# Values as a sixth integer unit, and rope's second product added by transfers: an attention layer with 4-bit weights

**Profile.** One profiled execution on the slowest core, in us unless ns is written; L12 is line 12 of the kernel. 1 busy time (PEld: TensorE's weight loads), 2 busy tenths in 40 slices (PEclk: granted clock), 3 DMA queues, 4 the chain that ended last, 5 costly groups with the idle time before them and its releaser, 6 DMA issues.

```text
span 1774.0 us, 34787 instructions
## 1 busy us (share of the span) xinstructions
PE 1691.2 (95%) x13270; PEld 933.0 (53%) x13270; DVE 1532.6 (86%) x2590; ACT 1375.9 (78%) x2341; POOL 60.2 (3%) x50
## 2 busy tenths in 40 slices
PE   5779999999999999999999999999999878999989
PEld 4545555555555555555555555555555534555443
DVE  5899999899989998999999899989999888776632
ACT  3658899999999989999898999999989885343410
POOL 0200000000000000000000000000000001111100
PEclk8899999999999999999999999999999998999999
DMA  7430121020102010210121011103023220100001
GB/s 232 142 93 1 49 49 49 1 64 22 49 1 84 13 37 25 61 31 20 37 49 49 1 56 30 49 1 85 2 61 106 73 76 20 72 37 25 37 25 48
DMA packets 118529, 87.02 MB, mean 49 GB/s; under 512 B 11868, under 2 KB 110564, under 8 KB 118372
## 3 DMA queue, kind: packets, MB, share of 16 engines
q1 hardware_dynamic: 117732, 84.73, 15.8%
q10 hardware_dynamic: 640, 0.13, 0.0%
HBM read 76.45 MB, written 8.39 MB: 48 GB/s over the span
## 4 chain that ended last, share of the span: by engine, by line
PE 68%; DVE 21%; issue 5%; DMA 3%; ACT 2%; SPq 1%; DVEq 0%; POOL 0%; ACTq 0%; POOLq 0%
PE pj L1629 9%; PE pj L1631 9%; PE tp L1641 8%; PE sa L1694 5%; PE sa L1986 4%; PE sbk L1986 4%; PE sbk L1694 4%; PE sa L1696 4%; PE sbk L1696 4%; PE cx L1678 3%; DVE y L812 2%; DVE work L751 2%; PE tp L1656 2%; DVE work L739 2%; DVE work L749 2%
## 5 line engine op out<-in xcount | busy, mean ns | idle before, releaser
L1315 ACT ACTIVATE pj<-pj,ratio 128x512 f32<-128x512 f32 x865 | 563.4, 690 | 88.7 <-PE pj L1631 84.3
L1629 PE MATMUL pj<-hid,wts 128*128 128x512 f16 x1024 | 392.3, 383 | 19.9 <-DVE work L751 8.7
L1631 PE MATMUL pj<-hid,wts 128*128 128x512 f16 x1024 | 390.2, 381 | 0.0
L1324 ACT ACTIVATE sbk<-sbk,wts 128x512 f32<-128x512 f32 x384 | 267.2, 696 | 9.1 <-PE sbk L1696 6.4
L1324 ACT ACTIVATE sa<-sa,wts 128x512 f32<-128x512 f32 x384 | 258.7, 674 | 12.1 <-PE sa L1696 8.4
L1641 PEld LDWEIGHTS tp<-wts,hid 128*128 128x128 f16 x3072 | 182.3, 98 | 29.3
L1629 PEld LDWEIGHTS pj<-hid,wts 128*128 128x128 f16 x1024 | 99.7, 97 | 178.0 <-ACT pj L1315 70.5
L1641 PE MATMUL tp<-wts,hid 128*128 128x128 f16 x3072 | 192.4, 219 | 0.0
L1631 PEld LDWEIGHTS pj<-hid,wts 128*128 128x128 f16 x1024 | 100.7, 98 | 79.8 <-issue 0.8
L1315 ACT ACTIVATE ex<-ex,ratio 128x512 f32<-128x512 f32 x193 | 131.4, 681 | 0.8 <-PE ex L1631 0.6
L784 DVE TENSOR_TENSOR work<-work 128x512 f32<-128x512 f32 x160 | 113.1, 707 | 4.4
(11 more groups left out here) (250 smaller groups left out, 2983.6 us busy)
## 6 DMA issues: line engine op xcount, KB each, us to landing
wts<-qo_d SPq DMA_DIRECT2D x64, 256.0 KB, 3.1
y<-x_d SPq DMA_DIRECT2D x7, 2048.0 KB, 8.2
wts<-qq_d SPq DMA_DIRECT2D x35, 256.0 KB, 3.1
int_even<-qq_d SPq DMA_DIRECT2D x29, 256.0 KB, 2.9
out_d<-y SPq DMA_DIRECT2D x11, 512.0 KB, 2.6
work<-qv_d SPq DMA_DIRECT2D x16, 256.0 KB, 6.9
work<-sv_d SPq DMA_DIRECT2D x16, 256.0 KB, 8.0
hid<-wb_d SPq DMA_DIRECT2D x4, 1024.0 KB, 8.9
```

The lines of the kernel that those rows point to most:

```text
L1315: act.activation(unit_bank[u][:, :], unit_bank[u][:, :], ACT.Copy, scale=ratio[:, KT * u + j:KT * u + j + 1]).then_inc(u_scaled[u], 1)
L1324: act.activation(out_bank[t % 2][:, :], out_bank[t % 2][:, :], ACT.Copy, scale=o_ratio[:, REP * t + h:REP * t + h + 1]).then_inc(o_scaled[ ...
L1629: mm(bank[:, :], w_int[:, u, j, :], hid[:, 0, j, CH * c:CH * (c + 1)], start=j == 0, stop=False, skip_group_check=True)
L1631: mm(bank[:, :], w_int[:, u, j, :], hid[:, 1, j, CH * c:CH * (c + 1)], start=False, stop=True, skip_group_check=True).then_inc(u_done[u], 1)
```

**Timings so far.**

- time, median of 3 runs (lowest to highest): 1778.08 us (1774.45 to 1778.12)
- time of the profiled execution: 1776.03 us
- its span: 1774.0 us
- TensorE (PE) busy: 1691.2 us, 95%
- VectorE (DVE) busy: 1532.6 us, 86%
- ScalarE (ACT) busy: 1375.9 us, 78%
- GpSimd (POOL) busy: 60.2 us, 3%
- mean granted TensorE clock: 0.986

**Reference program.**

```python
B, S, H = (32, 64, 1024); NH, NKV, HD = (32, 8, 128); GS = 128; ZERO = 8.0
def _dequant_matmul(x, qw, scales):
    w = (qw.astype(jnp.float32) - ZERO) * jnp.repeat(scales, GS, axis=0)
    return x @ w
q = _dequant_matmul(hidden_states, qw_q, scales_q)   # 4 heads for each of 8 kv heads
k = _dequant_matmul(hidden_states, qw_k, scales_k)
v = _dequant_matmul(hidden_states, qw_v, scales_v)
q = q * cos + rotate_half(q) * sin                   # rotate_half(x) = [-x2, x1]
k = k * cos + rotate_half(k) * sin
scores = einsum('bhqd,bhkd->bhqk', q, k) / sqrt(HD)  # causal mask, softmax
ctx = einsum('bhqk,bhkd->bhqd', attn, v)
return _dequant_matmul(ctx, qw_o, scales_o)
```

**Patch.**

- Values become a sixth unit: integers as weights, feature by token, 8 quanta of two 512-column matmuls in the bank of unit 2, seven rescalings between them. VectorE drains the bank with the last scale into a float32 buffer (v_drain), and in the next step TensorE turns it, four transposes of 128 by 128 in float32 (turn_values). The dequantizing passes of VectorE and ScalarE and the transfers of value weights and scales for them go; two pieces of integers per group come in their place, converted on VectorE as the others are.
- Rope's sine product is one operation over 128 partitions, and two transfers issued by GpSimd add its halves crosswise to the cosine product in SBUF (add_turned), except in the first step's first four units.
- The orders of all three engines within a step are new. Of a step's 42 rescalings of units, 6 are VectorE's and 36 ScalarE's (before, 2 and 33 of 35); of 24 output rescalings, 2 and 22 (before, 0 and 24). Loads are issued by steps instead of in a loop over groups.

```diff
 NU = len(UNITS)
-LANES = ((0, (0, 2, 4)), (4, (1, 3)))
+NI = NU + 1
+LANES = ((0, (0, 2, 4)), (4, (1, 3)), (17, (NU,)))
...
-INT_PIECES = 2 * NU
-INT_BATCHES = ((0, 4), (4, 7), (7, 10))
+INT_PIECES = 2 * NI
+INT_BATCHES = ((0, 4), (4, 8), (8, 12))
...
-        w_v = wts[:, INT_END:V_END].rearrange("p (l k n) -> p l k n", l=2, k=KT)
+        w_int = wts[:, 0:INT_END].rearrange("p (u k n) -> p u k n", u=NI, k=KT)
+        v32 = wts[:, INT_END:V_END].bitcast(f32)
...
-        unit_bank = [pj[0], pj[1], ex, pj[0], pj[1]]
+        unit_bank = [pj[0], pj[1], ex, pj[0], pj[1], ex]
...
+        def added_by_dma(p4, u):
+            return p4 != (0, 0) or u == NU - 1
+        def wait_sum(engine, p4, u):
+            if added_by_dma(p4, u):
+                engine.wait_ge(S["turned_in"], 32 * (upto(p4, NU, u + 1) - (NU - 1)))
+            else:
+                engine.wait_ge(S["rope_sum"], u + 1)
...
+            def add_turned(p4, u):
+                half = HD // 2
+                gp.wait_ge(S["u_read"], upto(p4, NU, u + 1))
+                gp.dma_start(ra[0:half, u % 2, :], rb[half:HD, :], accum_op=ALU.add).then_inc(S["turned_in"], 16)
+                gp.dma_start(ra[half:HD, u % 2, :], rb[0:half, :], accum_op=ALU.add).then_inc(S["turned_in"], 16)
+            def step(p4, ahead):
+                add_turned(p4, NU - 1)
+                for u in range(NU - 1):
+                    add_turned(ahead, u)
...
-            def dequant_scale(g, i):
-                slot = i % 2
-                dve.wait_ge(staged[slot], 32 * g + 32)
-                need(dve, S["w_ready"], PIECES * g + (i - 1))
-                dve.scalar_tensor_tensor(out=w32[:, slot, :], in0=stage[:, slot, 0, :].bitcast(i32), scalar=-8.0,
-                                         in1=stage[:, slot, 1, :], op0=ALU.add, op1=ALU.mult).then_inc(S["dq_scaled"], 1)
-            def dequant_split(g, i):
-                dve.wait_ge(S["dq_hi"], PIECES * g + (i + 1))
-                dve.scalar_tensor_tensor(out=piece_dst(i, 1), in0=w32[:, i % 2, :], scalar=col(S4 + 2),
-                                         in1=piece_dst(i, 0), op0=ALU.mult, op1=ALU.subtract).then_inc(S["w_ready"], 1)
...
-                need(dve, S["rope_sum"], upto(p4, NU, u))
+                if u:
+                    wait_sum(dve, p4, u - 1)
+                elif p4 != (0, 0):
+                    dve.wait_ge(S["turned_in"], 32 * (upto(p4, NU, 0) - (NU - 1)))
+                if added_by_dma(p4, u):
+                    dve.scalar_tensor_tensor(out=b, in0=src, scalar=ratio[:, last:last + 1], in1=tables(sin_t, CB),
+                                             op0=ALU.mult, op1=ALU.mult).then_inc(S["u_read"], 1)
+                    return
...
+            def v_drain(p4):
+                last = KT * NU + KT - 1
+                dve.wait_ge(u_done[NU], upto(p4, KT, KT))
+                need(dve, S["v_turned"], upto(p4, 1, 0))
+                dve.tensor_scalar(v32[:, :], unit_bank[NU][:, :], ratio[:, last:last + 1], None, ALU.mult).then_inc(S["v_drained"], 1)
...
@@ VectorE, step: the new order @@
             def step(p4, ahead, out4, between, pieces):
+                rescale(ahead, 2, 0)
                 rope_cos(p4, 4)
                 rope_sin(p4, 4)
+                between("rope", 4)
+                rescale(ahead, 1, 0)
                 soft_mask(p4, 0)
+                if out4:
+                    add_out(out4, 0)
                 pieces(4)
+                soft_max(p4, 0)
+                rescale(ahead, 2, 3)
+                soft_shift(p4, 0)
+                if out4:
+                    rescale_out(out4, 1, 2)
                 rope_high(p4, 4)
                 rope_split(p4, 4)
                 if out4:
                     add_out(out4, 1)
                 rope_cos(ahead, 0)
                 rope_sin(ahead, 0)
+                soft_mask(p4, 1)
+                pieces(0)
+                soft_max(p4, 1)
                 if out4:
                     add_out(out4, 2)
+                soft_shift(p4, 1)
+                rescale(ahead, 2, 5)
                 rope_cos(ahead, 1)
                 rope_sin(ahead, 1)
                 rope_high(ahead, 0)
                 between("rope", 1)
+                rope_split(ahead, 0)
+                soft_norm(p4, 0)
+                if out4:
+                    add_out(out4, 3)
+                rope_cos(ahead, 2)
+                pieces(1)
+                rope_sin(ahead, 2)
+                rope_high(ahead, 1)
+                between("rope", 2)
+                rope_split(ahead, 1)
+                pt_copy(p4, 0)
+                if out4:
+                    add_out(out4, 4)
+                rescale(ahead, 3, 6)
+                soft_norm(p4, 1)
+                rope_high(ahead, 2)
+                if out4:
+                    add_out(out4, 5)
+                rope_cos(ahead, 3)
                 pt_copy(p4, 1)
+                ctx_lo(p4, 0)
+                rope_sin(ahead, 3)
                 pieces(2)
+                between("rope", 3)
+                rope_split(ahead, 2)
+                rescale(ahead, 5, 5)
+                if out4:
+                    rescale_out(out4, 6, 2)
+                ctx_lo(p4, 1)
                 if out4:
                     add_out(out4, 6)
                     add_out(out4, 7)
                 pieces(3)
+                v_drain(ahead)
+                rope_split(ahead, 3)
                 between("end", 0)
...
-            def dequant_hi(g, i):
-                act.wait_ge(S["dq_scaled"], PIECES * g + (i + 1))
-                need(act, S["v_done"], NC * g)
-                act.activation(piece_dst(i, 0), w32[:, i, :], ACT.Copy, scale=col(S4 + 2)).then_inc(S["dq_hi"], 1)
...
             def v_copy(p4):
-                act.wait_ge(S["v_done"], upto(p4, 1, 1))
+                act.wait_ge(S["v_turned"], upto(p4, 1, 1))
...
-            def value_block(p4, i):
-                g, c = p4
-                if i == 0:
-                    pe.wait_ge(S["w_ready"], g * PIECES + PIECES)
-                    need(pe, S["pt_copied"], upto(p4, 2, 0))
-                for k in range(KT):
-                    for lw, lh in PARTS:
-                        last = mm(shared[:, P * i:P * (i + 1)], hid[:, lw, k, CH * c + P * i:CH * c + P * (i + 1)],
-                                  w_v[:, lh, k, :], start=(k == 0 and (lw, lh) == (0, 0)),
-                                  stop=(k == KT - 1 and (lw, lh) == (1, 0)))
-                if i == CT - 1:
-                    last.then_inc(S["v_done"], 1)
+            def turn_values(p4):
+                pe.wait_ge(S["v_drained"], upto(p4, 1, 1))
+                pe.wait_ge(S["masked"], upto(p4, 2, 2))
+                for i in range(CT):
+                    last = nc.tensor.transpose(shared[:, P * i:P * (i + 1)], v32[:, P * i:P * (i + 1)], id32)
+                last.then_inc(S["v_turned"], 1)
...
             def scores(p4, h):
                 if h == 0:
-                    pe.wait_ge(S["v_read"], upto(p4, 1, 1))
+                    need(pe, S["pt_copied"], upto(p4, 2, 0))
...
@@ TensorE, step: the new order @@
             def step(p4, ahead, out4):
                 quantum(ahead, 0, 0)
+                scores(p4, 0)
+                quantum(ahead, 0, 1)
...
                 scores(p4, 1)
+                quantum(ahead, 1, 5)
...
+                quantum(ahead, 2, 6)
+                turn_values(p4)
...
                 transpose_probs(p4, 0)
+                quantum(ahead, 3, 5)
+                quantum(ahead, 4, 3)
+                quantum(ahead, 5, 0)
...
                 weigh_values(p4, 0)
+                quantum(ahead, 5, 2)
...
                 transpose_probs(p4, 1)
...
+                weigh_values(p4, 1)
+                quantum(ahead, 5, 5)
...
+                quantum(ahead, 4, 7)
                 if out4:
                     out_quantum(out4, 7, 3)
+                quantum(ahead, 5, 7)
...
-                if r >= ROUNDS - CT:
-                    value_block((0, 0), r - (ROUNDS - CT))
+            for u, j in quanta(ROUNDS):
+                quantum((0, 0), u, j)
...
```

More of the change, by code:

```diff
@@ L157, in build @@
         S = {n: sem(n) for n in names.split()}
-        staged = [sem("staged0"), sem("staged1")]
         int_in = [sem("int_in0"), sem("int_in1")]
         wo_in = [sem("wo_in0"), sem("wo_in1")]
-        u_done = [sem(f"u_done{u}") for u in range(NU)]
-        u_scaled = [sem(f"u_scaled{u}") for u in range(NU)]
+        u_done = [sem(f"u_done{u}") for u in range(NI)]
+        u_scaled = [sem(f"u_scaled{u}") for u in range(NI)]
         rope_hi = [sem(f"rope_hi{u}") for u in range(NU)]
@@ L364, in _ @@
             load_x(0)
[L366 to L374, removed]
             def load_wo(g, t):
@@ L383, in load_out_scales @@
                 src = s_o_cols[ds(g * P, P), :]
-                if not isinstance(g, int):
-                    sp.wait_ge(S["o_step"], g * 3)
+                need(sp, S["o_step"], g * 3)
```

(205 more changed lines are left out.)

259 lines of the change are left out of this document (81 added, 178 removed).

**Outcome.** Run time went up by 0.96%.

The changed kernel takes 1794.14 us (median of 4 runs, 1789.85 to 1796.73) against 1776.26 us before (median of 4, 1774.01 to 1778.12): 1.0096 times as long, 95% interval 1.0077 to 1.0114. The profiled execution's span is 1787.9 us.

What follows compares the result with a forecast made beforehand. TensorE was taken to bound the 32 steps: 1.5 us less a step, minus about 0.3 us for new waits, over 31 steps gives about 39 us off 1776.26 us, so 1740 us, range 1720 to 1768.

Steps and rivals of the forecast that it cites:

- 0.3 us a step for new waits: In the 32 steps: about 0.3 us a step taken off the gain, for new waits between the engines' interlocking orders.
- the tail: Slower side, chance 0.09: a step's five transfer pairs need 45 us and become the path; step some 3 us more, kernel 1870 us.
- the 9 us at which the prediction let transfers become the path: GpSimd's transfers in a step: at 9 us a pair, five pairs need 45 us; no row priced an accumulating transfer.
- The sum on TensorE: TensorE, each step: loses 5.4 us of value blocks, gains 3.5 us of matmuls and four 0.44 us turns; net 1.5 us less.
- microsecond or two: Before and after the steps: no change expected, perhaps a microsecond or two.
- 39 us were forecast: Whole kernel: 31 steps at 1.2 to 1.3 us less each, about 39 us saved.
- stayed within the step: VectorE loses 7.2 us a step and takes 4.8 us; ScalarE gets one operation net; neither needs more than 40.6 us.

**Why the prediction was wrong.**

**The step that failed.** The forecast was 1740 us, in 1720 to 1768; the kernel took 1794.14 us, 1% more than before instead of 2% less. The prediction took off 0.3 us a step for new waits, on account of how closely the engines' orders interlock. The waits for the transfers' landings had no term in its sum: it kept the transfers for the tail, as a question of how long the five pairs of a step take together. Those waits cost 54 us, 1.7 us a step: with the two transfers of each unit left out and all else kept, the kernel took 1740.3 us in place of 1794.14 us. That is the main cause of the slowdown. It is latency, not load: a pair lands 3.65 us after its sine product in quiet, far under the 9 us at which the prediction let transfers become the path. But each landing stands between two operations of a fixed order, behind one sine buffer. Without transfers the next sine product starts as little as 4.4 us after the last one ends, and ScalarE reads the fourth unit's sum after 4.2 us. A pair that is 2 to 4 us late stops an engine, and both engines that it stops also rescale TensorE's banks. In all, VectorE and ScalarE waited 81 us for landings.

**What makes landings late**, by the runs. First, the room for descriptors: with 1024 bytes each 14th issue was 2.4 to 4 us late, 22 times; with 3072 bytes it was each 42nd, 7 times, and the kernel took 1779.19 us, 15 us less. Second, weight loads under way at the same time: 29 of some 120 pairs without a late issue landed over 4.5 us after the sine product; with loads of a quarter of their size 5 did, and the kernel took 1762.05 us, 32 us less. VectorE converts the same number of pieces in both, so it is the loads and not the conversions. Both together: 1754.94 us. The Trainium skill, page "DMA: Bandwidth & Descriptors", section "SWDGE vs HWDGE vs iDMA", says that descriptors of GpSimd's transfers lie in rings in a part of SBUF and that each DMA engine takes turns between its queues. The runs fit both: 22 against 7 stalls are what a room that fills up gives, and 3.65 us alone against up to 6.9 us beside loads what shared engines give; that the rings lie in SBUF no run here shows.

**The clock added a little.** Where a late landing kept TensorE idle for some 3 us, a short stretch at a lower granted clock followed (0.53 in 895.5 to 899.1 us, of the two levels 2.4 and 1.2 GHz mostly the lower). That happened once in each of the two longest steps, 45.9 and 47.1 us, and twice more near the ends; 3.6 us at 0.53 lose 1.7 us each time.

**The sum on TensorE was right to within 0.2 us a step.** Four value blocks of 5.4 us a step against 3.5 us of quanta and 0.44 us of float32 turns was to save 1.5 us, 1.2 to 1.3 us after the allowance for waits. In chunk 1, where TensorE had no idle time before the change and almost none without transfers, its busy time fell from 41.4 to 40.1 us, by 1.3 us. The 29 step intervals between the first and the last fell by 1.27 us each, 36.9 us in all, and everything before and behind them together grew by 2.5 us, near the "microsecond or two" that the prediction allowed. By the medians the kernel without transfers is 37 us faster than before, where 39 us were forecast. So the allowance of 0.3 us held for the new orders themselves, though part of it went to TensorE's work and not to waits. The gain comes from fewer columns, not from longer matmuls: integers need two matmuls for each block of rows where the two-part weights needed three, 16 of 512 columns (8192) in place of 96 of 128 (12288), at nearly the same time for 128 columns (54 and 56 ns).

**VectorE and ScalarE stayed within the step**, as forecast. VectorE's busy time fell by 93 us. ScalarE, busy 94 to 95% without transfers, did not hold TensorE up, but it has only about 2 us a step to catch up with. Of the 81 us of waits for landings, 54 us became time of the kernel.

**Against this order, the transfers bought more than they cost.** With the adds back on VectorE and all else changed the kernel took 1881.13 us, since VectorE is then busy for up to 45.9 us of a step. In this order and with these shares of the rescalings the change could not do without them. Giving the six more rescalings back to ScalarE would not have helped: it was busy 38.1 us of a 40.2 us step and would need about 42.2 us (an estimate, from 0.68 us for one; not run). Moving only the fourth unit's add back, the one behind the most waiting (36 us), made it 1805.75 us: waits for landings fell to 48 us, and VectorE had 1.4 us a step more.

**What stays open.** Whether a second sine buffer, or ScalarE's operation on the fourth unit moved some operations later, would hide landings of 5 to 7 us was not tried; nor were other orders with the adds on VectorE. Of the 15 us between 1754.94 and 1740.3 us, 9 us lie in the first and last intervals; the rest was not taken apart.

**What to carry to other kernels.**

An operation that leaves a busy engine for a transfer turns 0.7 us of work into a latency with a tail. Look not at its median (3.65 us here) but at the latest landings, at what else the DMA engines carry then, and at how many microseconds the waiting engine's order leaves before it needs the data (4.2 to 4.4 us here at the tightest places). If that engine is over 90% busy and feeds the engine on the path, most of the tail is paid: here 51 to 66% of the waits in four kernels. Leave the transfer out first, with what it would have added, to see what the rest of a change is worth: here −37 us hid behind +54 us. And the wait with the largest total has a price only together with what removes it: 36 us of waiting went, and the add that replaced them cost more.

**What the runs showed of the hardware.**

- The room for descriptors of GpSimd's transfers can run full at a low rate: with 1024 bytes and one pair of 128 KB transfers each 8 us or so, each 14th issue stalled for 2.4 to 4 us, with "issue" as the only cause in the profile; with three times the room it was each 42nd.
- An accumulating transfer from SBUF to SBUF of 128 KB landed 3.2 us after its issue in the median (2.7 to 7.2 us), the first of a pair after 2.7 us; a pair of them, issued 0.5 us apart, in quiet landed 3.65 us after the product.
- A low mean share of the DMA engines is no shield: it was 0.29 and 0.37 in two neighbouring stretches of 47 us, and 0.66 in the window in which the longest step waited.
